# Routing of the second layer by blocks of 512 tokens, and the routed units in reverse order, in a macaron block

**Trace summary.** One profiled execution on the slowest core, in us unless ns is written; L12 is line 12 of the kernel. 1 busy time (PEld: TensorE's weight loads), 2 busy tenths in 40 slices (PEclk: granted clock), 3 DMA queues, 4 the chain that ended last, 5 costly groups with the idle time before them and its releaser, 6 DMA issues.

```text
span 919.3 us, 16699 instructions
## 1 busy us (share of the span) xinstructions
PE 750.2 (82%) x4344; PEld 570.9 (62%) x4344; DVE 710.6 (77%) x1881; ACT 510.5 (56%) x1102; POOL 525.1 (57%) x541
## 2 busy tenths in 40 slices
PE   3688479999990898988997899879498799999940
PEld 3577358888870556655665566556376688888830
DVE  5888759999982588896776688665588799999934
ACT  2555258988970444453552446333364488989840
POOL 1777705666675254765544777576584316767670
PEclk9998879999995589997795799687589899999975
DMA  8011635565634000000000000000012545655519
GB/s 299 32 53 50 188 86 158 163 169 156 166 89 147 18 24 23 3 1 1 1 2 0 16 13 16 7 18 19 15 43 77 157 112 156 168 160 166 154 46 280
DMA packets 67850, 79.40 MB, mean 86 GB/s; under 512 B 8881, under 2 KB 49969, under 8 KB 67377
## 3 DMA queue, kind: packets, MB, share of 16 engines
q1 hardware_dynamic: 57808, 58.11, 22.5%
q0 software_dynamic: 9984, 20.60, 6.6%
HBM read 56.00 MB, written 28.00 MB: 91 GB/s over the span
## 4 chain that ended last, share of the span: by engine, by line
PE 52%; POOL 14%; DVE 13%; issue 12%; DMA 4%; ACT 3%; SPq 1%; POOLq 0%; DVEq 0%; ACTq 0%
PE m_bank L63 9%; PE m_bank L65 9%; PE m_bank L64 9%; POOL scattered L316 7%; PE r_score L944 5%; PE r_out L958 4%; POOL r_o_rstd L866 3%; POOL y_rows L474 2%; PE m_bank L527 2%; PE m_bank L536 2%; DVE r_probs L1229 2%; DVE m_h_lo L688 1%; DMA y_rows<-m_y,number 1%; DMA last_y<-y_rows 1%; PE r_turn L1064 1%
## 5 line engine op out<-in xcount | busy, mean ns | idle before, releaser
L474 POOL DMA_INDIRECT y_rows<-m_y,number x184 | 191.3, 1040 | 62.6 <-issue 62.0
L688 DVE TENSOR_TENSOR m_h_lo<-m_h,m_h_hi 128x512 fp32r<-128x512 f32 x248 | 171.6, 692 | 3.4
L606 ACT ACTIVATE m_h<-m_bank,bias_of 128x512 f32<-128x512 f32 x184 | 128.6, 699 | 42.6 <-PE m_bank L65 39.6
L678 DVE CAST m_h_hi<-m_h 128x512 fp32r<-128x512 f32 x248 | 111.7, 451 | 26.0 <-ACT m_h L606 25.4
L1229 DVE TENSOR_TENSOR r_probs<-r_score,r_mask 128x512 f32<-128x512 f32 x128 | 87.7, 687 | 47.5 <-PE r_score L944 46.3
L866 POOL TENSOR_TENSOR r_o_rstd<-r_o_var,r_power 128x16 f32<-128x16 f32 x32 | 93.1, 2910 | 47.6 <-DVE r_o_var L1268 47.4
L316 POOL DMA_INDIRECT scattered<-late_rows,place x64 | 68.0, 1063 | 32.5 <-issue 18.8
L63 PE MATMUL m_bank<-m_x_hi,m_w_hi 128*128 128x512 f32 x184 | 80.9, 440 | 2.8 <-DVE m_x_lo L647 2.8
L958 PE MATMUL r_out<-r_probs,r_values 128*32 128x128 f32 x1024 | 81.3, 317 | 0.0
L316 POOL DMA_INDIRECT scattered<-rows,place x64 | 65.6, 1025 | 24.7 <-issue 16.2
L65 PE MATMUL m_bank<-m_x_hi,m_w_lo 128*128 128x512 f32 x184 | 73.2, 398 | 0.0
(11 more groups left out here) (225 smaller groups left out, 1879.2 us busy)
## 6 DMA issues: line engine op xcount, KB each, us to landing
m_unit_rows<-scattered SPq DMA_DIRECT2D x46, 260.0 KB
m_w_raw<-in_experts SPq DMA_DIRECT2D x46, 258.5 KB
m_w_raw<-in_experts SPq DMA_DIRECT2D x46, 256.0 KB, 2.7
scattered<-in_padding SPq DMA_DIRECT2D x16, 260.0 KB
y_in<-y_rows SPq DMA_DIRECT2D x16, 256.0 KB, 3.9
last_y<-y_rows SPq DMA_DIRECT2D x8, 512.0 KB, 7.4
y_rows<-m_y,number POOLq DMA_INDIRECT x184
x<-in_x SPq DMA_DIRECT2D x4, 512.0 KB, 5.6
```

The lines of the kernel that those rows point to most:

```text
L474: pool.indirect_dma_start(y_rows, bass.IndirectOffsetOnAxis(ap=number[p][:, j:j + 1], axis=0), c["y"][p][:, j, :], None).then_inc(s[f"y_se ...
L606: act.activation(c["h"][:, k, :], up_bank[k][:, :], ACT.Gelu_apprx_tanh, bias=bias).then_inc(s["gelu_done"], 1)
L678: dve.tensor_copy(c["h_hi"][:, p, k, :], c["h"][:, k, :]).then_inc(s["h_high"], 1)
L688: dve.tensor_tensor(c["h_lo"][:, p, k, :], c["h"][:, k, :], c["h_hi"][:, p, k, :].bitcast(F32), ALU.subtract).then_inc(s["h_split"], 1)
```

**Old kernel.**

| | us |
|---|---|
| median of 3 runs | 915.08 (914.65 to 918.32) |
| profiled execution, its own time | 921.1 |
| its span | 919.3 |
| TensorE matmul busy | 750.2 (82% of the span) |
| VectorE busy | 710.6 (77%) |
| GpSimd busy | 525.1 (57%) |
| ScalarE busy | 510.5 (56%) |

**Computes.**

```python
def ffn(x):                                     # x: 16 x 256 x 128
    xf = x.reshape(-1, D)                       # 4096 tokens
    routing = softmax(xf @ router_w.T + router_b)              # 8 experts
    sel_w, sel_idx = top_k(routing, 2)
    sel_w = sel_w / sel_w.sum(-1, keepdims=True)
    comb = zeros_like(routing).at[arange(U)[:, None], sel_idx].set(sel_w)
    acc = _ffn(xf, shared_w1, shared_b1, shared_w2, shared_b2) # gelu, 128 -> 512 -> 128
    for w1, b1, w2, b2, we in zip(..., comb.T):
        acc = acc + we[:, None] * _ffn(xf, w1, b1, w2, b2)
    return acc

def attention(x):                               # 16 heads, key size 8, value size 16
    q, k, v, g = x @ Wq + bq, (x @ Wk + bk) * scaling, x @ Wv + bv, x @ Wg + bg
    qk = einsum("bhsd,bhtd->bhst", rotate(q), rotate(k)) * decay_mask
    qk = qk / clip(abs(qk.sum(-1)), 1.0)
    out = head_norm(einsum("bhst,bhtd->bhsd", qk, v))
    return (silu(g) * out) @ Wo + bo

x = x + 0.5 * ffn(layernorm(x))
x = x + attention(layernorm(x))
x = x + 0.5 * ffn(layernorm(x))
```

**Change tried.** The routing of the second layer goes by blocks of 512 tokens for its statistics, scale and rows, each stage in a round of its own: statistics and scale in rounds 4, 6, ... 16, the first copy of the rows in rounds 5, 7, ... 17 on ScalarE, the transposes and logits in rounds 6, 8, ... 16, the second copy one round after the first. A quarter of 1024 tokens is chosen in rounds 8, 12 and 16 and placed in rounds 9, 13 and 17. GpSimd's scale stands ahead of `scale(0, ...)` in its round. Of the last quarter, the rows of its first block are made in the attention part, the rest in the first shared units, one unit earlier than before; the tables of the units come after shared unit 2, not 3.

In both layers the units are numbered in reverse, so that those without rows come first. `wait_of` gives, for each unit, the value of `units_ready` that the load of its rows waits for: one for a unit without rows (the tables are done), one more for others (GpSimd has seen the whole scatter land). The wait for the fills stays for all.

```diff
@@ -159,6 +159,10 @@
 
+def block_tiles(j):
+    return slice(j * UT, (j + 1) * UT)
+
+
 class Routing:
@@ -166,11 +170,15 @@
 
-    def stats(self, dve, chain, k):
-        row_stats(dve, chain, self.t["x"], self.r["m"], quarter_tiles(k))
-
-    def scale(self, pool, k):
-        row_scale(pool, self.t, self.r["m"], quarter_tiles(k), self.f * QUARTERS + k + 1)
+    def scaled(self, b):
+
+        return b // 2 + 1 if self.f == 0 else QUARTERS + b + 1
+
+    def stats(self, dve, chain, tiles):
+        row_stats(dve, chain, self.t["x"], self.r["m"], tiles)
+
+    def scale(self, pool, tiles):
+        row_scale(pool, self.t, self.r["m"], tiles, self.scaled(tiles.start // UT))
 
@@ -354,7 +362,8 @@
         dve.tensor_copy(r["row_of"][:, :], row_f[:, :])
-        dve.tensor_copy(r["fill_row"][:, :], next_row[:, :]).then_inc(self.s["experts_done"], 1)
+        dve.tensor_scalar(r["wait_of"][:, :], passed[:, :, EXPERTS - 1], -1.0, 2.0 * self.f + 2.0, ALU.mult, ALU.add)
+        dve.tensor_copy(r["fill_row"][:, :], next_row[:, :]).then_inc(self.s["units_ready"], 1)
 
@@ -391,8 +400,8 @@
         self.scattered, self.y_rows = t["scattered"][f], t["y_rows"][f]
-        self.late = ((2, 0), (3, 3)) if f == 0 else ((3, 1),)
-        self.tables_at = 5 if f == 0 else 3
+        self.late = ((2, 0), (3, 3)) if f == 0 else ((3, 0),)
+        self.tables_at = 5 if f == 0 else 2
 
@@ -423,10 +432,12 @@
             first = sp.value_load(r["row_of"][0:1, bass.ds(u, 1)], min_val=0, max_val=PAD_UNIT + UNIT)
+            ready = sp.value_load(r["wait_of"][0:1, bass.ds(u, 1)], min_val=1, max_val=4)
+            sp.wait_ge(s["units_ready"], ready)
             sp.dma_start(c["unit_rows"][p][:, :, :], scattered[bass.ds(first, UNIT), :]
...
 
-        need(sp, "experts_done", 1)
+        need(sp, "units_ready", 1)
         for u in range(2):
@@ -439,7 +450,6 @@
 
-        need(sp, "scattered", 16 * TOP * TILES)
         need(sp, "filled", 16 * EXPERTS)
@@ -460,6 +470,9 @@
         t, s, c = self.t, self.s, self.c
+        self.need(pool, "scattered", 16 * TOP * TILES)
+        self.need(pool, "units_ready", 1)
+        pool.memset(t["ready"][:, :], 0.0).then_inc(s["units_ready"], 1)
         need, y_rows = self.need, self.y_rows
@@ -668,7 +681,9 @@
                 if like == first:
-                    routing.first_rows(dve, 2 * quarter)
+                    if self.f == 0:
+                        routing.first_rows(dve, 2 * quarter)
+                    need(dve, "rows_first", 2 * quarter + 1)
                     routing.first_rows(dve, 2 * quarter + 1)
@@ -725,11 +740,31 @@
 
-HIDDEN = ((0, 6), (1, 10), (2, 14))
-
-
-def block_tiles(j):
-    return slice(j * UT, (j + 1) * UT)
+def event(like, first):
+
+    b = (like - first) // 2
+    return b if (like - first) % 2 == 0 and 0 <= b < BLOCKS - 1 else None
+
+
+def stats_block(like):
+    return event(like, 4)
+
+
+def rows_block(like):
+    return event(like, 5)
+
+
+def turn_block(like):
+    b = event(like, 6)
+    return b if b is not None and b < BLOCKS - 2 else None
+
+
+def choose_quarter(like):
+    return like // 4 - 2 if like in (8, 12, 16) else None
+
+
+def place_quarter(like):
+    return like // 4 - 2 if like in (9, 13, 17) else None
 
@@ -867,16 +902,15 @@
 
-            for quarter, first in HIDDEN[:-1]:
-                at = like - first - 4
-                if not 0 <= at < 4:
-                    continue
-                if at == 0:
-                    rows = range(4) if late else ()
-                else:
-                    rows = range(4 * at + 2 * late, 4 * at + 2 * late + 2)
-                for n in rows:
-                    routing.scatter(pool, quarter, n // QT, n % QT)
+            quarter, at = (like - 9) // 4, (like - 9) % 4
+            if like < 9 or quarter > 1:
+                rows = ()
+            elif at == 0:
+                rows = range(4) if late else ()
+            else:
+                rows = range(4 * at + 2 * late, 4 * at + 2 * late + 2)
+            for n in rows:
+                routing.scatter(pool, quarter, n // QT, n % QT)
 
@@ -909,14 +943,15 @@
             scatters(like, 1)
+            j = stats_block(like)
+            if j is not None:
+                routing.scale(pool, block_tiles(j))
+                if j % 2:
+                    routing.ids(pool, j // 2)
             if 1 <= like <= BATCH:
...
                 row_scale(pool, t, m, block_tiles(block_in(like)), block_in(like) + 1)
-            for quarter, first in HIDDEN:
-                if like == first:
-                    routing.scale(pool, quarter)
-                    routing.ids(pool, quarter)
 
@@ -965,11 +1000,10 @@
             if c == 0:
-                for quarter, first in HIDDEN:
-                    if b in (first + 1, first + 2):
-                        past(pe, t["s"], 1, "logit_kept", 2 * quarter + b - first)
-                    if b == first + 4:
-                        past(pe, t["s"], 1, "places_done", quarter + 1)
+                if turn_block(b) is not None:
+                    past(pe, t["s"], 1, "logit_kept", turn_block(b) + 1)
+                if place_quarter(b) is not None:
+                    past(pe, t["s"], 1, "places_done", place_quarter(b) + 1)
             for half in range(2):
@@ -1016,13 +1050,12 @@
                 score_pair(0, 2, b, q)
-                for quarter, first in HIDDEN:
-                    if b in (first + 1, first + 2):
-                        pe.wait_ge(s["heads_kept"], (b - 1) * CH)
-                        routing.turn(pe, 2 * quarter + b - first - 1, route_bank)
-                    if b == first + 4:
-                        pe.wait_ge(s["heads_kept"], (b - 1) * CH)
-                        routing.place(pe, quarter, route_bank)
+                if turn_block(b) is not None:
+                    pe.wait_ge(s["heads_kept"], (b - 1) * CH)
+                    routing.turn(pe, turn_block(b), route_bank)
+                if place_quarter(b) is not None:
+                    pe.wait_ge(s["heads_kept"], (b - 1) * CH)
+                    routing.place(pe, place_quarter(b), route_bank)
             if new:
@@ -1035,9 +1068,8 @@
                 outputs(0, 8, b, q)
-                for quarter, first in HIDDEN:
-                    if b in (first + 1, first + 2):
-                        routing.route(pe, 2 * quarter + b - first - 1, route_bank)
+                if turn_block(b) is not None:
+                    routing.route(pe, turn_block(b), route_bank)
 
@@ -1056,6 +1088,9 @@
                 outputs(1, 0, b, q)
+            if not mid and place_quarter(like) is not None:
+                pe.wait_ge(s["heads_kept"], (b - 1) * CH)
+                routing.place(pe, place_quarter(like), route_bank)
             if old:
@@ -1095,8 +1130,6 @@
             step(b, b)
-        pe.wait_ge(s["heads_kept"], BATCH * CH)
-        routing.place(pe, HIDDEN[-1][0], route_bank)
 
@@ -1148,18 +1181,20 @@
                 square(1, b - 1, p)
-            for quarter, first in HIDDEN:
-                if like == first + 1:
-                    routing.act_rows(act, 2 * quarter, 0, t["s"]["rows_first"])
+            if place_quarter(like) is not None:
+                routing.tanh(act, place_quarter(like))
+            if rows_block(like) is not None:
+                routing.act_rows(act, rows_block(like), 0, t["s"]["rows_first"])
+            if rows_block(like - 1) is not None:
+                routing.act_rows(act, rows_block(like - 1), 1, t["s"]["rows_second"])
             if like < BATCH:
...
                 spread_out(spread_hi[p], q_all)
-            for quarter, first in HIDDEN:
-                if like in (first + 1, first + 2):
-                    routing.keep_turned(act, 2 * quarter + like - first - 1, route_bank)
+            if turn_block(like) is not None:
+                routing.keep_turned(act, turn_block(like), route_bank)
             if like < BATCH:
@@ -1184,13 +1219,6 @@
                 act.activation(g_act[p][:, :, :], g_raw[p][:, :, :], ACT.Silu).then_inc(s["g_done"], 1)
-            for quarter, first in HIDDEN:
-                if like == first + 1:
-                    routing.act_rows(act, 2 * quarter + 1, 0, t["s"]["rows_first"])
-                if like in (first + 2, first + 3):
-                    routing.act_rows(act, 2 * quarter + like - first - 2, 1, t["s"]["rows_second"])
-                if like == first + 3:
-                    routing.tanh(act, quarter)
             if 1 <= like <= BATCH:
@@ -1305,12 +1333,11 @@
                 masks(1, 0, b)
-            for quarter, first in HIDDEN:
-                if like in (first + 1, first + 2):
-                    routing.keep_logits(dve, 2 * quarter + like - first - 1, route_bank)
-                if like == first + 4:
-                    routing.gates(dve, quarter)
-                    routing.place_rows(dve, chain, quarter, route_bank)
+            if turn_block(like) is not None:
```

(43 more changed lines are left out.)

**Forecast.** TensorE was taken to bound the kernel nearly everywhere, with gains where it stands still. The terms 11.8 + 2 + 3 + 3.5 + 4.5 = 24.8 us led from 915.1 to about 890 us; expected 891, 8 times in 10 between 874 and 906.

**Outcome.** The kernel now needs 3.3% less time.

| | before | after |
|---|---|---|
| median, us | 914.87 (914.1 to 918.32, 4 runs) | 886.75 (878.79 to 890.41, 4 runs) |
| ratio to before | 1 | 0.9674, 95% interval 0.9604 to 0.9744 |
| profiled execution, its own time | 921.1 | 887.14 |
| its span | 919.3 | 885.3 |
| mean granted TensorE clock of that span | 0.869 | 0.889 |

The kernel is faster by 28 us, or 3.3%. The runs after lie 12 us apart, at granted clocks of 0.884 to 0.906; those before lie 4 us apart. The profiled execution of the kernel before took 921.1 us, 3 us more than the slowest of its four runs, so the two traces lie 34.0 us apart where the medians lie 28 us apart.

What follows compares the result with a forecast made beforehand.

Steps and rivals of the forecast that it cites:

- the 3.5 us for the first routed rows of the first layer: First layer: units without rows come first and skip the scatter, so row loads, issued from 116.7, come some 3.5 us earlier.
- the 11.8 us of stalls ahead of the transposes: Attention part: TensorE's stalls before a routed block's transposes (7.1 and 4.7 us) vanish with rows written one round ahead.
- the clock would give 2 us: Attention part behind the first stall: granted clock, 0.78 against 0.93 before it, recovers somewhat; counted as 2 us.
- placing and half the statistics between the last addition and the second layer: Between attention and second layer: half the statistics goes, 0.8 us, and the third quarter's placing moves earlier, 2.2 us.
- the second layer would save 4.5 us: Second layer: the remaining 3.5 us of waits for routed rows go, with about 1 us behind them.
- The way to be slower: Rows, choice and place ahead of query and head work cost 1.7 us in each of 13 rounds: about 926 us; slower 0.07.

**Why the prediction was right in sum, and wrong in two steps and one size.**

The forecast was 891 us, 874 to 906, from a sum of 24.8 us; measured were 886.75 us, 28 us less than before. The step that failed outright is the 3.5 us for the first routed rows of the first layer: nothing of it came.

The main cause is where the routing stages stand in the attention part: a round apart from one another, and GpSimd's scale ahead of its long power. Before, a quarter's statistics came at the end of a round, the scale behind a power of 2.9 us for the heads, and TensorE transposed the rows in the very next round; it stood still three times, 11.8 us in all. After the change no such wait is left, and the attention part is 24.5 us shorter, of the 34.0 us between the two traces. With the distances and the order on GpSimd taken back, and the blocks of 512 tokens, the units and the tables kept, the kernel took 908.4 us, with 15.0 us more idle time of TensorE in the attention part behind its first rounds, and waits for the rows of 14.4 us by name. With only the scale moved ahead, in the old kernel, the waits fell to 3.5 us and the kernel took 907.5 us, against 918.1 for the old kernel in that series: about a third of the gain. The distances without the new order on GpSimd were not run. With the part on the units left out and all else kept, it took 883.4 us, no more than the full change.

The steps below are from one trace of each kernel; the medians lie 28 us apart, not 34.0.

- That the 11.8 us of stalls ahead of the transposes would go: right. None was left, and TensorE's idle time in the attention part fell by 11.9 us.
- That the clock would give 2 us: mis-sized, and by the traces the largest term. TensorE's busy time in the attention part fell by 12.6 us for the same work, with the granted clock at 0.85 against 0.81. In its first rounds, untouched by the change, the clock was lower after (0.60 against 0.72) and cost 7.1 us; behind them it was 0.90 against 0.82 and gave 19.8 us. With only the scale moved ahead, and the same first rounds as the old kernel, it gave 10.7 us behind them. How much of this the change earned is open: with the stages late again TensorE had more idle time than in the old kernel (55.8 against 49.7 us) and still a clock of 0.85 in its profile. Over whole runs the clocks were 0.867 to 0.886 for the old kernel, 0.873 to 0.886 with the stages late again, 0.884 to 0.906 for the new one, which speaks for a part of it being the distances' own. The Trainium skill, TensorE: Matmul & The Clock Gate, Part 1, says that a gate grants the full clock or half of it by how busy the engine has been. The traces agree on the two levels: back-to-back matmuls of 512 columns started 0.23 us apart where the granted clock was 1.00 and 0.43 us apart where it was 0.50. But in them the clock does not follow the sum of the idle time, and it fell again and again in the new kernel too, where from 357 to 626 us TensorE never stood still for more than 1.7 us and had 0.91 in the mean.
- That placing and half the statistics between the last addition and the second layer would save 3 us: right. From the start of that addition to the second layer's first matmul it took 6.4 us before and 3.0 us after.
- That the loads of the first routed rows in the first layer would come 3.5 us earlier, as units without rows skip the scatter: wrong. TensorE waited 15.7 us, not 15.2 us. The step took the end of the fills' issues (111.7 us) as the end of the wait for them, and what stood between that and the loads as the scatter's. In the old kernel SyncE's queue waited 3.7 us more for the fills to land and then only 0.5 us for the scatter, and sent the first load 0.7 us later. So at most 0.5 us was to be had, and reading one more value ahead of the load took it back: in the new kernel the fills landed 4.1 us behind the last issue, and the load went out 1.3 us after that. With the wait for the landing of the fills taken away too the loads went out 4.3 us earlier and TensorE's wait fell by 2.0 us. The old kernel with the reverse units alone took 912.6 us, a ratio of 0.9943 (0.9912 to 0.9975) to the old kernel, but in its trace the routed rows came no earlier: 24.0 us behind the tables of the units, 23.7 us in the old kernel.
- That the second layer would save 4.5 us: under in size, 7.1 us, and wrong in its cause. From its first matmul to the first transposes of routed rows it took 57.6 us, not 62.2, the wait of 3.5 us being gone; behind them 154.3 us, not 156.9, at a clock of 1.00, not 0.98 (in the first 16 us 1.00, not 0.79; that the wait ahead of them had lowered it is likely, not shown). The prediction had the saving from the units that skip the scatter; without them the first stretch took 57.4 us. About half of what it saved hangs on the last quarter and the tables coming one unit earlier: TensorE's idle time in it was 9.3 us before and 4.4 us after, and 7.0 us with only these put back.

So that the whole came out within 5 us is in good part luck: a clock term and a second layer that were too small made up for a term of 3.5 us that was not there. The way to be slower, extra work ahead of the query work in nearly every round, did not show: between 317 and 640 us ScalarE's wait ahead of the query's copy was 49.6 us in 15 pieces after, 54.8 us in 12 before, so it still waited for its input there.

**What to carry to other kernels.**

When side work runs inside a pipelined loop, put the handovers between engines into rounds of their own, and look at what stands ahead of the short step in the queue of the engine that does it: here a scale of 1.7 us behind a power of 2.9 us kept ScalarE waiting for 3.85 us and TensorE for 2.93 us. Before taking a wait out of a list of waits, find when each of them ends in the trace, by its landing and not by the end of its issue; taking the last one away is worth only the distance to the one before it, here 0.5 us. Stages at a distance cost no time here: with them the same matmuls of the attention part ran in 17.8 us less.

**What the runs showed that was not expected.**

- Eight transfers of 260 KB between two places of DRAM, issued over 10 us, kept the queue that waited for them for another 3.3 to 4.1 us behind the last issue, in the first layer of seven kernels. A load issued into that stretch took 5.1 us to its first use, against 3.0 us for one issued once it was over.
- The same program spread over 12 us from run to run (the kernel without the wait for the fills 878.4 to 890.9 us, at clocks of 0.884 to 0.902), while the old kernel's seven runs in that series lay within 5 us. The first rounds of the attention part, the same 281 matmuls in all eight kernels, took 49.8 to 57.0 us at clocks of 0.80 to 0.60.
- GpSimd's power on 128x8 took 1.65 us and on 128x4 1.03 us, against 2.9 us on 128x16: a part of its cost of about 0.4 us, estimated from these three, doesn't shrink with the columns.
